# Reordering the queues of ScalarE and TensorE ahead of the first neighbour products of a graph network

**Profile.** One profiled execution on the slowest core, in us unless ns is written; L12 is line 12 of the kernel. 1 busy time (PEld: TensorE's weight loads), 2 busy tenths in 40 slices (PEclk: granted clock), 3 DMA queues, 4 the chain that ended last, 5 costly groups with the idle time before them and its releaser, 6 DMA issues.

```text
span 125.3 us, 2479 instructions; the slowest of 8 cores (124.5 to 125.3 us)
## 1 busy us (share of the span) xinstructions
PE 112.7 (90%) x802; PEld 101.0 (81%) x802; DVE 95.4 (76%) x297; ACT 68.8 (55%) x198; POOL 57.5 (46%) x84
## 2 busy tenths in 40 slices
PE   4997999997999999999999999997989987899900
PEld 4987859995979999999999999996989633578900
DVE  0358998999962796999797969998889975663590
ACT  4339867647692550876593835252885833431261
POOL 6577050484010090724876989689998200000000
PEclk9999999999999999999999999999999999999995
DMA  3989920000000000000000600000000000000004
GB/s 98 235 233 320 284 108 8 3 5 0 0 0 5 0 3 5 0 0 3 5 0 0 173 0 0 0 5 0 0 3 3 0 5 0 0 0 0 0 0 167
DMA packets 2478, 5.23 MB, mean 42 GB/s; under 512 B 288, under 2 KB 928, under 8 KB 2464
## 3 DMA queue, kind: packets, MB, share of 16 engines
q1 hardware_dynamic: 2160, 4.40, 12.3%
q0 software_dynamic: 160, 0.52, 1.5%
q10 hardware_dynamic: 144, 0.13, 0.3%
HBM read 4.53 MB, written 0.52 MB: 40 GB/s over the span
## 4 chain that ended last, share of the span: by engine, by line
PE 54%; DVE 15%; POOL 12%; ACT 6%; DMA 6%; issue 3%; SPq 1%; DVEq 0%
PE ps L1135 14%; PE ps L1325 11%; PE ps L1339 10%; PE ps L1362 8%; DMA x_pack<-in_x_pack 6%; DVE stats L878 3%; POOL gL L441 2%; PE ps L1270 2%; DVE X L913 2%; PE ps L1160 2%; POOL ends_hot L489 1%; POOL mates L500 1%; POOL ends_hot L488 1%; DVE addend L944 1%; PE ps L1250 1%
## 5 line engine op out<-in xcount | busy, mean ns | idle before, releaser
L441 POOL TENSOR_TENSOR gL<-g,gH 128x256 fp32r<-128x256 f32 x21 | 16.2, 799 | 16.9 <-ACT gH L532 16.8
L532 ACT ACTIVATE gH<-g 128x256 fp32r<-128x256 f32 x28 | 11.0, 416 | 13.7 <-DVE g L950 13.4
L1325 PE MATMUL ps<-gH,BTH 128*128 128x256 f32 x128 | 16.9, 285 | 0.0
L1339 PE MATMUL ps<-gL,BTH 128*128 128x256 f32 x128 | 16.7, 283 | 0.0
L1325 PEld LDWEIGHTS ps<-gH,BTH 128*128 128x128 f32 x128 | 15.9, 190 | 0.1
L1339 PEld LDWEIGHTS ps<-gL,BTH 128*128 128x128 f32 x128 | 15.9, 191 | 0.1
L944 DVE SCALAR_TENSOR_TENSOR addend<-g,cols,ps 128x256 f32<-128x256 f32 x32 | 13.2, 469 | 2.2 <-ACT g L532 2.2
L950 DVE SCALAR_TENSOR_TENSOR g<-ps,cols,addend 128x256 f32<-128x256 f32 x28 | 12.0, 478 | 3.5 <-PE ps L1339 3.1
L1362 PE MATMUL ps<-QH,TH 128*128 128x256 f32 (+1 forms) x40 | 11.4, 285 | 0.0
L1362 PE MATMUL ps<-QL,TH 128*128 128x256 f32 (+1 forms) x40 | 11.2, 279 | 0.0
L1362 PE MATMUL ps<-QH,TL 128*128 128x256 f32 (+1 forms) x40 | 11.2, 279 | 0.0
(11 more groups left out here) (275 smaller groups left out, 313.5 us busy)
## 6 DMA issues: line engine op xcount, KB each, us to landing
adj_sb<-in_adj SPq DMA_DIRECT2D x4, 256.0 KB, 6.0
x<-in_x SPq DMA_DIRECT2D x1, 512.0 KB, 9.6
nv<-in_nv_pack SPq DMA_DIRECT2D x1, 512.0 KB, 10.5
l_pack<-in_l_pack SPq DMA_DIRECT2D x1, 512.0 KB, 11.0
x_pack<-in_x_pack SPq DMA_DIRECT2D x1, 384.5 KB, 3.8
x_pack<-in_x_pack SPq DMA_DIRECT2D x1, 256.0 KB, 7.1
w_pack<-in_w_pack SPq DMA_DIRECT2D x1, 256.0 KB, 8.6
out_x<-X SPq DMA_DIRECT2D x1, 256.0 KB, 2.7
```

Source lines behind the costliest of these rows:

```text
L441: G.tensor_tensor(gL[new][:, a], g[new][:, a], raw(gH[new][:, a]), ALU.subtract).then_inc(pool_done, 1)
L532: return A.activation(out_, in_, ACT.Copy, **more)
L1325: T.matmul(wide(a), BTH[:, m, block_of(a)], z[:, m], start=m == 0 and a % 2 == 0, stop=False, skip_group_check=True)
L1339: last = T.matmul(wide(a), BTH[:, m, block_of(a)], zl[:, m], start=False, stop=a % 2 == 1 and m == NB - 1, skip_group_check=True)
```

**Starting point.**

| | us |
|---|---|
| time, median of 3 runs | 127.15 (126.88 to 127.18) |
| time of the profiled execution | 127.15 |
| its span on the slowest core | 125.3 |
| TensorE matmuls busy in the span | 112.7 (90%) |
| VectorE busy | 95.4 (76%) |
| ScalarE busy | 68.8 (55%) |
| GpSimd busy | 57.5 (46%) |

**Computes.**

```python
def graph_conv(x, adj, w_loop, w_neigh, b):
    loop = einsum('bnd,dh->bnh', x, w_loop)
    neigh = einsum('nm,bmh->bnh', adj, einsum('bnd,dh->bnh', x, w_neigh))
    return loop + neigh + b

# layer 0, with adj 512 x 512 and D = 128
h = relu(graph_conv(x, adj, w1_loop, w1_neigh, b1))
h = relu(graph_conv(h, adj, w2_loop, w2_neigh, b2))
x = layernorm(x + (x + h) * 0.5)

# layer 1: eight Euler steps
h = x @ fc_in_w.T + fc_in_b
w_eff = w * clip(d, 0, 1) @ w.T
for _ in range(8):
    ax = einsum('nm,bmd->bnd', adj, h)
    f = sigmoid(alpha)[:, None] * 0.5 * (ax - h) + h @ w_eff - h + x
    h = h + f / 8
x = layernorm(x + h)
# layer 2: products with sums of adj and of a softmax; layer 3: attention over 256 edges
```

**Change tried.** No instruction is added or taken away; two queues change their order. On ScalarE the diagonal of block 1 and the exponential of the sigmoid move behind the copies of the transposed blocks 2 and 3; the exponential moves further, behind the mean and the low-part branch. The copy of the polynomial's first power (`v`) and the one that scales it (`vc.1`) move behind the copies of w2 and of the row of r. On TensorE the products of `v` move from between the transposes of blocks 2 and 3 to behind the row of r.

```diff
-    "tensor": """awake.0.13 loop.0 z.0 bt.0 bt.1 awake.0.2 z.1 bt.2 v bt.3 loop.1 n1hi.0 rrow chk n1hi.1 n1mid n1low n1lo.0
+    "tensor": """awake.0.13 loop.0 z.0 bt.0 bt.1 awake.0.2 z.1 bt.2 bt.3 loop.1 n1hi.0 rrow v chk n1hi.1 n1mid n1low n1lo.0
...
-    "scalar": """w1 xt.0 bh.0 rdiag.0 xt.1 bh.1 z.0 bh.2 bt.0 bt.1 rdiag.1 sig z.1 bt.2 bt.3 rdiag.2 rdiag.3 v vc.1 w2 rrow
-        mean lowt nv h1.0.0 h1.0.1 pw0 sv.6 h1.1.0 h1.1.1 vc.2 z2 pw1 triple vc.3 vc.4 sv.5 q.0 rstd.0.0 vc.5 vc.6
+    "scalar": """w1 xt.0 bh.0 rdiag.0 xt.1 bh.1 z.0 bh.2 bt.0 bt.1 z.1 bt.2 bt.3 rdiag.1 rdiag.2 rdiag.3 w2 rrow v vc.1 mean
+        lowt sig nv h1.0.0 h1.0.1 pw0 sv.6 h1.1.0 h1.1.1 vc.2 z2 pw1 triple vc.3 vc.4 sv.5 q.0 rstd.0.0 vc.5 vc.6
```

**Outcome.** Run time stayed within half a per cent, up by 0.5%.

| | before | after |
|---|---|---|
| time, median us | 127.18 | 127.82 |
| ratio, 95% interval | | 1.005 (1.0031 to 1.0068) |
| time of the profiled execution, us | 127.15 | 127.87 |
| its span on the slowest core, us | 125.3 | 126.1 |
| granted clock of TensorE, by core | 0.984 to 0.998 | 0.985 to 0.997 |

The kernel became slower, by 0.64 us in the medians; the interval says 0.4 to 0.9 us. The granted clock stayed the same. The medians are over seven runs of each kernel, and the ratio leaves out one run of the kernel before, at 130.86 us, in a slower state that some executions fall into.

What follows compares the result with a forecast made beforehand. TensorE was taken to set the pace from 12.9 to 29.1 us. The terms -0.37 + 0.45 + 0.26 + 0.1 - 0.05 give +0.39 us, forecast 127.53 us (0.3% slower), range 127.15 to 127.85.

Steps and rivals of the forecast that it cites:

- the path to the delay: TensorE before batch 1's neighbour products: polynomial's products after the row of r, then ScalarE's copy, then hand-over: 0.45, 0.26, 0.1 us.
- The gain in front: Batch 0's neighbour products on TensorE: start 0.37 us earlier, with the polynomial's 0.45 us gone from between block transposes.
- the move that the prediction priced at nothing: ScalarE's diagonal and exponential, taken from ahead of the block copies: claimed to have cost no time there.
- The delay of batch 1: Batch 1's neighbour products wait for ScalarE's polynomial copy over shared PSUM bank 1: start near 17.5 instead of 17.10 us.
- hand-over: Between TensorE and ScalarE around the polynomial's copy, before batch 1: about 0.1 us added.
- the check: TensorE's check ahead of batch 1: its 0.1 us hides in the wait, entered in the sum as -0.05 us.
- The strongest way to another result: Behind 19 us ScalarE's and VectorE's h1 steps set the pace, absorbing batch 1's delay: 126.8 us; no separate chance given.

**Why the prediction was right, and where its working was off.**

The prediction was 127.53 us, slower by 0.3%, in a range of 127.15 to 127.85; the kernel took 127.82 us against 127.18, a ratio of 1.005 (1.0031 to 1.0068), close to the upper end of the range. The direction and the wait that causes it were forecast rightly. The size was forecast too small: +0.39 us against +0.47 in the traces and +0.64 in the medians. One step of the path to the delay was not as forecast.

**The main cause.** The first neighbour products of batch 1 write PSUM bank 1, into which the polynomial's first power was computed, and therefore wait for ScalarE's copy of that power. The change put this copy behind the row of r, so TensorE, which nothing had held there, waited for it. The products of batch 1 started 3.01 us behind those of batch 0 instead of 2.16. With the power in bank 3 and that wait gone, all else as changed, the kernel took 127.18 us against 127.29 for the kernel before in the same session (ratio 1.000, 0.9982 to 1.0017), and the distance fell to 2.60 us. So 0.41 us of the delay goes with the wait. The 0.44 us that stay are the power's own products, which now stand there and are paid for by the 0.40 us gained in front. The sum to the second convolution is 0.41 + 0.44 - 0.40, and 0.02 us behind batch 1, +0.47 us.

**The gain in front: right in size.** The prediction had the products of batch 0 starting 0.37 us earlier, because the polynomial's 0.45 us leaves the stretch between the transposes and the last block's copy can then only follow the copy before it. The traces show 0.40 us (from 2.05 to 1.65 us behind z, the product of batch 1 with the neighbour weight). It also said that moving one diagonal and the exponential away from ahead of ScalarE's block copies gains nothing. Moved by themselves they left 2.04 us and a time of 127.21 us against 127.29 (ratio 0.999, 0.9976 to 1.0004), so in the old order of TensorE that holds. It does not hold on every core in the new one: with TensorE's new order and ScalarE's old one, batch 0's products started 0.09 to 0.19 us later on four of the eight cores than on the others, where ScalarE came to the copy of z only after the exponential. Part of the front gain on those cores is thus owed to the move that the prediction priced at nothing.

**The delay of batch 1: the copy was held by ScalarE's queue, and not by its products.** The prediction let the power's copy start when its products end: 0.45 us of products, 0.26 of copy and 0.1 of hand-over, less 0.05 for the check, +0.76 us. The traces show +0.85. The copy waits for whichever is later of two things: its products, which ended at 17.50, and the row's copy, which let it start at 17.58. The prediction left the second out. What stands between the row's end on TensorE and batch 1 is thus the row's copy up to the start of the next (17.58 - 17.06 = 0.52), the power's copy (0.27) and the hand-over to TensorE (18.00 - 17.85 = 0.15), 0.94 us in all, where formerly the check's 0.11 us stood. As long as the wait stands, the 0.45 us of moved products lie hidden under the row's copy: with them put back between the transposes and ScalarE's new queue kept, the distance was still 2.99 us, and the kernel took 128.28 us against the same 127.29 (ratio 1.0071, 1.0043 to 1.0100); it lost the front gain as well.

The forecast path can be seen alone, with TensorE's new order and ScalarE's old one, where the copy waits for its products only: the distance was 2.95 us, +0.79. So 0.03 us of the error are small terms: the copy and the two hand-overs took 0.44 us and not 0.36, less the check, which took 0.11 us off and not 0.05. The other 0.06 us is the row's copy. That a path without it came so close is luck: the two bounds happen to lie 0.06 to 0.08 us apart.

**Neither half alone is the culprit.** With TensorE's new order and ScalarE's old one the kernel took 127.81 us against 127.29 (ratio 1.0047, 1.0032 to 1.0062). Each half makes nearly the whole delay, and both together make it once, since the two run side by side. Their costs must not be added: measured to the start of the second convolution they are +0.85 us for ScalarE's order and +0.64 us for TensorE's alone, and +0.47 together. The 0.64 us of TensorE's order alone has a second part, since ScalarE then stalls on the late products ahead of the row's copy, and VectorE waits 1.1 us for that row.

**Nothing absorbed it: right.** The strongest way to another result was that the steps for h1 on ScalarE and VectorE set the pace later. From the start of batch 1 to the second convolution the chain took 7.06 us before (24.16 - 17.10) and 7.08 after (25.08 - 18.00). The row's copy on ScalarE started 3.75 us behind z instead of 4.13 (17.09 - 13.34 and 17.02 - 12.89), and this gave nothing back.

The +0.47 us of the traces lies inside the interval of the medians' difference, 0.4 to 0.9 us. Averaged over the eight cores and over all executions that count for the ratios, the span is 125.52 us after and 125.06 us before (28 executions of the later session), +0.46 us. So no cost outside this stretch is needed to explain the result.

The Trainium skill, "PSUM — Partial Sum Buffer", section "Engine vs sequencer instructions", says that ScalarE's queue is strictly first in, first out. The traces agree: in the run with ScalarE's new queue and TensorE's old order, the products had ended over 3 us earlier, and the power's copy still started only behind the row's, at 17.79 behind 17.30.

**What to carry to other kernels.**

Before a stage is moved later, list who waits for it, and above all who waits only because a PSUM bank is shared: such a reader needs none of the data, and another bank removes the wait (here 127.8 to 127.2 us). A copy starts at the later of its data and its turn in the queue, so the delays of both are compared and not added, and each of two moves can carry the full price alone. Clearing the queue in front of a copy gains only if the copy waits for its engine; the idle time and its releaser in the timeline tell that beforehand. Read them on all cores, and read them again for the order that the rest of the change will make, since a wait that hid the queue may go with it.

**What the runs showed of the hardware.**

A ScalarE copy of 128 x 512 takes 0.60 us, but the next one starts 0.49 us behind it (17.09 and 17.58), so the copy behind it is held for less than that duration. The Trainium skill, "ScalarE: Activation LUTs", section "What ACT_TABLE_LOAD costs", has back-to-back activations overlap by about 93 ns; the trace shows 0.11 us.

The hand-over from the end of the power's copy to the stalled matmul took 0.14 to 0.15 us, but from the end of block 3's copy to the first product of batch 0 it took 0.04 us (14.95 to 14.99). What makes the difference is not shown. From TensorE to a waiting copy it took 0.02 to 0.04 us; the forecast had 0.1 us in all for the two.
